# Cross-attention and FP4 feed-forward: quantization blocks laid out adjacent, f16 scales in pairs, gating of two token tiles moved, all queues reordered

### What is the reference?

```python
x = x + cross_attention(layernorm(x), ctx)      # 16 heads, 77 context rows, float32
x = x + ffn(layernorm(x))

def fp4_quant_dequant(x):                       # blocks of 16 along the last dim
    xb = x.reshape(shape[:-1] + (shape[-1] // 16, 16))
    scale = jnp.maximum(jnp.max(jnp.abs(xb), axis=-1, keepdims=True) / 6.0, 1e-12)
    idx = jnp.searchsorted(_MID, jnp.abs(xb / scale))
    return (_GRID[idx] * jnp.sign(xb / scale) * scale).reshape(shape)

def fp4_linear(x, w):
    return jnp.einsum('bsk,nk->bsn', fp4_quant_dequant(x), fp4_quant_dequant(w))

def ffn(x):                                     # x: .., 512; inner width 1408
    h = jax.nn.silu(fp4_linear(x, w_gate)) * fp4_linear(x, w_up)
    return fp4_linear(h, w_down)
```

### What does the change do?

The host permutation goes: the 16 values of a block are adjacent in memory. Block maxima reduce 16 adjacent elements; the multiplications by a scale repeat one scale 16 times. For the two f16 multiplications each scale is written twice, side by side, in a 32-bit word, and is read as a pair eight times. GpSimd writes these doubled tables, in memory that the reciprocals used, and so first waits until the whole scale group has been divided. For tiles 0 and 1 (12 of 24 gate_up results), ScalarE copies the up part from PSUM with its gain and GpSimd multiplies it with silu; before, VectorE did both in one operation for all tiles. The loads, the transposes and the lists of all five engines have a new order; some weight units are now rounded before the attention starts.

```diff
-GATED_BY_POOL = frozenset()
+GATED_BY_POOL = {(0, 1), (4, 0), (2, 1), (0, 0), (3, 1), (1, 1), (2, 0), (5, 1), (3, 0), (5, 0), (1, 0), (4, 1)}
-def blocks(ap, run):
-    return ap.rearrange("p (g k b) -> p g k b", k=BLK, b=run)
-def per_block(scales, run):
-    return scales.rearrange("p (g b) -> p g b", b=run).unsqueeze(2) \
-        .to_broadcast([P, scales.shape[1] // run, BLK, run])
+def blocks(ap):
+    return ap.rearrange("p (b k) -> p b k", k=BLK)
+def per_block(scales):
+    return scales.unsqueeze(2).to_broadcast([P, scales.shape[1], BLK])
+def in_pairs(ap):
+    return ap.rearrange("p (b k two) -> p b k two", k=BLK // 2, two=2)
+def pair_per_block(words):
+    pairs = words.bitcast(F16).rearrange("p (b two) -> p b two", two=2)
+    return pairs.unsqueeze(2).to_broadcast([P, words.shape[1], BLK // 2, 2])
+def twice(scales):
+    return scales.unsqueeze(2).to_broadcast([P, scales.shape[1], 2])
 def block_maxima(nc, dve, u, n):
-    run = u.runs[n]
-    nc.vector.tensor_reduce(u.amax[n].rearrange("p (g b) -> p g b", b=run),
-                            u.values[n].rearrange("p (g k b) -> p g b k", k=BLK, b=run),
-                            AX.X, ALU.max, apply_absolute_value=True).then_inc(u.amax_done, 1)
+    nc.vector.tensor_reduce(u.amax[n], blocks(u.values[n]), AX.X, ALU.max, apply_absolute_value=True) \
+        .then_inc(u.amax_done, 1)
...
             def w_tables(k):
+                for u in SCALE_GROUPS[k]:
+                    pool.wait_ge(w_units.normed, nth("w_over_scale", u))
...
-                nc.gpsimd.tensor_tensor(tops, w_split[:, 0:size], w_rest[:, 0:size], ALU.subtract) \
+                nc.gpsimd.tensor_tensor(tops, twice(w_split[:, 0:size]), twice(w_rest[:, 0:size]), ALU.subtract) \
...
-                nc.gpsimd.tensor_tensor(rests, scales, tops, ALU.subtract).then_inc(tables_ready[k], 1)
+                nc.gpsimd.tensor_tensor(rests, twice(scales), tops, ALU.subtract).then_inc(tables_ready[k], 1)
...
             def w_high(u):
-                nc.vector.tensor_tensor(blocks(halves_of("w", u, 0), run), blocks(steps_of(u), run),
-                                        per_block(table_of(w_steps_high, u), run), ALU.mult).then_inc(high["w"], 1)
+                nc.vector.tensor_tensor(in_pairs(halves_of("w", u, 0)), in_pairs(steps_of(u)),
+                                        pair_per_block(placed_words(u)[:, 0]), ALU.mult).then_inc(high["w"], 1)
             def w_low(u):
-                nc.vector.tensor_tensor(blocks(halves_of("w", u, 1), run), blocks(steps_of(u), run),
-                                        per_block(table_of(w_steps_low, u), run), ALU.mult).then_inc(low["w"], 1)
+                nc.vector.tensor_tensor(in_pairs(halves_of("w", u, 1)), in_pairs(steps_of(u)),
+                                        pair_per_block(placed_words(u)[:, 1]), ALU.mult).then_inc(low["w"], 1)
...
 # ScalarE's list, twelve such pairs
+            silus(2, 0)
+            ups(2, 0)
 # GpSimd's list, twelve such calls
+            gated_by_pool(2, 0)
+            gated_by_pool(0, 0)
 # SyncE's list: the first loads
+            load_u(2)
+            load_x(0)
             load_ctx()
-            load_x(0)
-            load_x(1)
             load_wk()
+            load_u(5)
+            load_x(1)
 # VectorE's list: its start
+            w_maxima(2)
+            w_inverse(2)
             x_statistics(0)
+            x_minus_mean(0)
+            w_round(2)
+            w_rounded(2)
+            w_maxima(5)
             x_statistics(1)
```

More of the change, by code:

```diff
@@ new lines @@
+    "gated": ((0, 2), (1, 2), (0, 3), (2, 3), (2, 2), (4, 2), (4, 3), (5, 3), (3, 3), (3, 2), (1, 3), (5, 2)),
+    "gated_by_pool": ((2, 0), (0, 0), (4, 1), (4, 0), (2, 1), (0, 1), (3, 0), (5, 1), (3, 1), (1, 0), (5, 0), (1, 1)),
+    "h_bound": (0, 2, 4, 3, 1, 5),
+    "h_factors": (0, 2, 4, 3, 1, 5),
+    "h_high": (0, 2, 4, 3, 1, 5),
+    "h_inverse": (0, 2, 4, 3, 1, 5),
+    "h_low": (0, 2, 4, 3, 1, 5),
+    "h_maxima": (0, 2, 4, 3, 1, 5),
+    "h_over_scale": (0, 2, 4, 3, 1, 5),
+    "h_round": (0, 2, 4, 3, 1, 5),
@@ L254, with __init__ @@
 class Units:
-    def __init__(self, kind, values, runs, amax, rec, gain, sems):
-        self.kind, self.values, self.runs, self.amax, self.rec, self.gain = kind, values, runs, amax, rec, gain
+    def __init__(self, kind, values, amax, rec, gain, sems):
+        self.kind, self.values, self.amax, self.rec, self.gain = kind, values, amax, rec, gain
         self.amax_done, self.div_done, self.rec_done, self.normed = sems[0:4]
@@ L313, in over_scale @@
     pool.wait_ge(u.rec_done, u.nth("inverse", n))
[L314 to L315 removed]
+    nc.gpsimd.tensor_tensor(blocks(u.values[n]), blocks(u.values[n]), per_block(u.rec[n]), ALU.mult) \
         .then_inc(u.normed, 1)
@@ L415, in program, with units @@
             at += width
-        def units(kind, values, runs, gain):
+        def units(kind, values, gain):
             counts = [v.shape[1] // BLK for v in values]
@@ L423, in units @@
             else:
-                amax, rec = [sb(f"{kind}_{n}", [P, sum(counts)]) for n in ("amax", "rec")]
+                amax = sb(f"{kind}_amax", [P, sum(counts)])
+                rec = w_words[:, 0, :] if kind == "w" else sb(f"{kind}_rec", [P, sum(counts)])
             sems = [sem(f"{kind}_{n}") for n in
@@ L429, in units @@
                             for t in (amax, rec)]
-            return Units(kind, values, runs, amaxes, recs, gain, sems), amax
+            return Units(kind, values, amaxes, recs, gain, sems), amax
         def flat(ap):
@@ L479, in steps_of, with words_of, placed_words @@
         def steps_of(u):
-            size = w_units.values[u].shape[1]
-            home = squares_of("w", u) if u in STEPS_IN_PSUM else w_units.values[u]
-            return home.bitcast(F16)[:, 0:size]
-        def table_of(table, u):
-            return table[:, u * UW // BLK:u * UW // BLK + w_units.values[u].shape[1] // BLK]
+            return w_units.values[u].bitcast(F16)[:, 0:w_units.values[u].shape[1]]
+        def words_of(u):
+            return w_words[:, :, u * UW // BLK:u * UW // BLK + w_units.values[u].shape[1] // BLK]
+        def placed_words(u):
+            if u not in PLACED:
+                return words_of(u)
+            count = w_units.values[u].shape[1] // BLK
+            return sq_ps[:, SQUARES["words", u][0], 0:2 * count].rearrange("p (part b) -> p part b", part=2)
         def squares_of(kind, n):
@@ L744, in w_tables @@
             def w_tables(k):
-                scales, tops, rests = [group_columns(t, k) for t in (w_amax, w_steps_high, w_steps_low)]
+                scales, *words = [group_columns(t, k) for t in (w_amax, w_words[:, 0, :], w_words[:, 1, :])]
+                tops, rests = [w.bitcast(F16).rearrange("p (b two) -> p b two", two=2) for w in words]
                 size = scales.shape[1]
+                for u in SCALE_GROUPS[k]:
+                    pool.wait_ge(w_units.normed, nth("w_over_scale", u))
                 if k > 0:
@@ L833, in _ @@
             h_times_scale(0)
+            h_times_scale(2)
+            h_low(0)
+            h_over_scale(4)
+            gated_by_pool(3, 1)
+            h_low(2)
+            gated_by_pool(1, 0)
             h_over_scale(3)
-            h_low(0)
-            h_times_scale(2)
-            h_over_scale(4)
-            h_low(2)
+            gated_by_pool(5, 0)
+            h_times_scale(4)
+            gated_by_pool(1, 1)
+            h_low(4)
             h_over_scale(1)
             h_low(3)
-            h_times_scale(4)
-            h_low(4)
             h_over_scale(5)
@@ L1013, in _ @@
             warm()
+            product_k()
+            turn_x(0)
             turn_x(1)
-            product_k()
-            turn_x(2)
-            turn_x(0)
-            product_v()
-            queries(0, 0)
             queries(0, 1)
             turn_x(3)
+            queries(0, 0)
+            turn_x(2)
+            product_v()
+            queries(1, 0)
             spread_v()
             queries(1, 1)
+            scores(0, 0)
+            turn_largest(0)
+            turn_largest(1)
@@ L1039, in _ @@
-            scores(2, 0)
             weigh_values(0, 0)
             scores(2, 1)
+            turn_probs(0, 1, 0)
+            scores(1, 2)
+            weigh_values(0, 1)
+            turn_probs(1, 1, 1)
+            scores(2, 2)
+            turn_probs(1, 1, 0)
+            scores(3, 1)
+            weigh_values(1, 1)
+            turn_att(0)
+            scores(2, 0)
+            out_product(0)
+            turn_probs(2, 0, 1)
+            scores(3, 0)
             turn_probs(1, 0, 1)
             turn_probs(1, 0, 0)
-            weigh_values(0, 1)
@@ L1072, in _ @@
             out_product(3)
+            gate_up(2, 0)
+            gate_up(0, 0)
+            gate_up(4, 0)
+            gate_up(4, 1)
             gate_up(2, 1)
             gate_up(0, 1)
-            gate_up(4, 1)
-            gate_up(2, 0)
-            gate_up(0, 0)
```

(362 more changed lines are left out.)

579 lines of the change are left out of this document (198 added, 381 removed), and 47 rows, old and new, of tables (FILL_ORDER, HALF_ORDER, SILU_ORDER, SQUARE_ORDER).

### Where does the old version spend its time?

One profiled execution on the slowest core, in us unless ns is written; L12 is line 12 of the kernel. 1 busy time (PEld: TensorE's weight loads), 2 busy tenths in 40 slices (PEclk: granted clock), 3 DMA queues, 4 the chain that ended last, 5 costly groups with the idle time before them and its releaser, 6 DMA issues. The chain is left out here.

```text
span 221.6 us, 2711 instructions; the slowest of 8 cores (216.0 to 221.6 us)
## 1 busy us (share of the span) xinstructions
PE 178.0 (80%) x809; PEld 107.5 (49%) x809; DVE 184.1 (83%) x255; ACT 111.8 (50%) x274; POOL 108.8 (49%) x78
## 2 busy tenths in 40 slices
PE   6349994999799887794899796999698767898493
PEld 6349583988578445551344332444244433343141
DVE  0140999979998989999999999899889999989513
ACT  2050355538979994933387363336485446252200
POOL 5020059997960430065465034425937994854400
PEclk9955899569999999559999999999799999999889
DMA  6999999500001245914624879700000496673724
GB/s 69 283 365 305 339 299 206 230 0 3 0 3 36 59 99 104 242 33 95 142 49 99 191 163 279 172 0 1 3 0 0 95 186 145 148 175 68 173 58 189
DMA packets 54582, 28.28 MB, mean 128 GB/s; under 512 B 50779, under 2 KB 50907, under 8 KB 54056
## 3 DMA queue, kind: packets, MB, share of 16 engines
q1 hardware_dynamic: 54280, 28.11, 50.6%
q10 hardware_dynamic: 288, 0.00, 0.1%
HBM read 14.48 MB, written 1.05 MB: 70 GB/s over the span
## 5 line engine op out<-in xcount | busy, mean ns | idle before, releaser
L985 PE MATMUL tp<-gu,xT 128*128 128x512 f16 (+1 forms) x288 | 60.2, 368 | 11.9 <-DVE w_raw L1627 7.6
L314 POOL TENSOR_TENSOR w_raw<-w_raw,w_rec 128x1024 f32<-128x1024 f32 (+1 forms) x17 | 38.7, 2295 | 32.0 <-DVE w_rec L309 32.0
L985 PEld LDWEIGHTS tp<-gu,xT 128*128 128x128 f16 x288 | 27.9, 99 | 44.1 <-issue 13.3
L321 ACT ACTIVATE sq<-w_raw 128x1024 f32<-128x1024 f32 (+1 forms) x23 | 22.8, 993 | 21.5 <-DVE w_raw L332 8.9
L283 DVE TENSOR_REDUCE w_amax<-w_raw 128x64 f32<-128x1024 f32 (+1 forms) x17 | 31.6, 1873 | 1.1 <-DMA w_raw<-in_ffn_w 1.0
L1000 PE MATMUL sc<-dnT,gu 128*128 128x512 f16 x99 | 24.1, 394 | 5.1 <-DMA dnT<-half 2.9
L326 DVE SCALAR_TENSOR_TENSOR w_raw<-sq,w_raw 128x1024 f32<-128x1024 f32 (+1 forms) x23 | 26.8, 1165 | 1.5 <-ACT sq L321 1.5
L332 DVE SCALAR_TENSOR_TENSOR w_raw<-sq,w_raw 128x1024 f16<-128x1024 f32 (+3 forms) x21 | 24.1, 1150 | 0.1
L1000 PEld LDWEIGHTS sc<-dnT,gu 128*128 128x128 f16 x99 | 9.7, 100 | 17.9 <-issue 4.4
L1518 DVE TENSOR_TENSOR half<-w_raw,w_steps_high 128x1024 f16<-128x1024 f16 (+1 forms) x17 | 17.1, 1005 | 1.4 <-POOL w_steps_low L757 1.3
L972 PE MATMUL tp<-wo,aT 128*128 128x512 f32 x32 | 16.8, 672 | 1.1 <-ACT aT L1131 1.1
(11 more groups left out here) (113 smaller groups left out, 292.4 us busy)
## 6 DMA issues: line engine op xcount, KB each, us to landing
w_raw<-in_ffn_w SPq DMA_DIRECT2D x16, 512.0 KB, 17.8
x_res<-in_x SPq DMA_DIRECT2D x2, 512.0 KB, 9.2
dnT<-in_wkT SPq DMA_DIRECT2D x1, 1024.0 KB, 11.6
gu<-in_wqT SPq DMA_DIRECT2D x1, 1024.0 KB, 14.0
dnT<-in_wvT SPq DMA_DIRECT2D x1, 1024.0 KB, 15.2
wo<-in_woT SPq DMA_DIRECT2D x1, 1024.0 KB, 20.9
out<-x_res SPq DMA_DIRECT2D x4, 256.0 KB, 2.0
gu<-half SPq DMA_TRANSPOSE x17, 3.8
```

The costliest lines, as they stand in the source:

```text
L314: nc.gpsimd.tensor_tensor(blocks(u.values[n], u.runs[n]), blocks(u.values[n], u.runs[n]), per_block(u.rec[n], u.runs[n]), ALU.mult) \
L321: nc.scalar.activation(sq, u.values[n], ACT.Square, scale=ROUND_K ** 0.5).then_inc(u.squared, 1)
L985: last = nc.tensor.matmul(bank_of(name)[:, 0:width], yT[:, a, c, t * P:(t + 1) * P], gu[:, units_[0]:units_[-1] + 1, w, :, c * P:(c + 1) * P],
```

### How fast was the old version?

| | |
|---|---|
| time, median of 3 runs | 223.06 us (222.38 to 223.63) |
| time of the profiled execution | 223.43 us |
| span of the profiled core (slowest of 8; 216.0 to 221.6) | 221.6 us |
| TensorE matmul busy | 178.0 us (80%) |
| VectorE busy | 184.1 us (83%) |
| ScalarE busy | 111.8 us (50%) |
| GpSimd busy | 108.8 us (49%) |
| read from HBM | 14.48 MB |

### Did it help?

New time over old: 0.9402, so faster.

The kernel after takes 0.9402 of the time of the kernel before (95% interval 0.9336 to 0.9468), that is 13.4 us less than its 223.33 us (11.9 to 14.8 us less); the two clean executions took 209.27 and 210.36 us.

The account below looks back on a forecast made before the run. VectorE was taken to set the pace. Front maxima 2, early rounding 3, later maxima 10 and gating 5, less 3 for held-up multiplications, gave 17 us; TensorE takes back 3, leaving 14: from 223 to 209 us, between 201 and 219.

Parts of the forecast that it names:

- Cost of a maximum: VectorE's block maximum over 1024 values: 1.23 us when adjacent, in place of 1924 to 1994 ns; 17 us saved in all.
- VectorE's total: VectorE's busy time over the kernel: 184 us, less 22 for maxima and gating, with 3 lost to held-up multiplications.
- The front stretch: Between 20 and 40 us, loads keep DMA engines 98% busy; of 7 us saved on maxima there, 2 count.
- Gating, 5 us: Gate_up results: ten gatings of 467 ns and two short ones leave VectorE, worth 5 us.
- held-up multiplications: VectorE's f16 multiplications: median stays 694 ns, but a busier GpSimd may hold up more, costing 3 us.
- Rounding units early, 3 us: Between 20 and 40 us: freed VectorE time is used to round some units early, worth 3 us more.
- GpSimd 11 us more work: GpSimd gets twelve products and doubled tables, perhaps 11 us; it is half idle between 120 and 140 us.
- TensorE as the next limit: TensorE, already busy 16.14 of 20 us between 120 and 140 us, becomes the limit and takes back some 3 us.
- For the maxima it counted 12 us: Cheaper VectorE maxima: 2 us counted between 20 and 40 us and 10 us behind that stretch.

Follow-up runs that it names:

- whole layout alone: Kernel before, own lists and gating, but adjacent blocks, paired f16 scales and doubled tables: no clean execution, span of undisturbed dies 207.3 us beside 219.1.
- everything but the layout: Kernel after with its lists and moved gating, but strided blocks and plain f16 scale tables: ratio 0.9898 to the kernel before, span 216.8 us.
- the gating put back: Kernel after, but all 24 gatings on VectorE, the twelve copies and GpSimd products gone: ratio 0.9423 to the kernel before, 210.26 and 211.10 us.
- GpSimd's part of the layout alone: Kernel before, but GpSimd's multiplications repeat one scale over 16 adjacent values, maxima and halves still strided: ratio 0.9894, 219.15 to 220.92 us.

### Why was the prediction right?

The forecast was 209 us, between 201 and 219; the ratio puts the kernel at 210 us. The main cause is the one it named: VectorE set the pace, and a block maximum over 1024 values fell from 1.92 us to 1.21 us when its 16 values became adjacent. With that alone changed in the old kernel the time fell to 0.9608, 8.7 us of the 13.4. With the whole layout alone, the median span of a die's four cores fell from 219.1 to 207.3 us; with everything but the layout it only fell to 216.8. The sum came out in part by luck all the same: one step misread the profile, two terms were too large and one cause was missing.

**Cost of a maximum: right.** The estimate of 1.23 us came from reductions over adjacent scores (634 ns for 462, 469 ns for 308). Measured: 1.21 us. From the forms over 1024 and 512 values, one element costs 1.04 ns adjacent ((1207 - 673) / 512), 1.67 ns at 128 bytes apart ((1894 - 1040) / 512, with the median of the eleven gate and up units) and 1.82 ns at 32 bytes apart ((1994 - 1064) / 512, hidden values). The Trainium skill, page "SBUF — State Buffer", section "Specifications (TRN2)", gives SBUF lines of 16 bytes of which an access pattern wants at least two hits for full bandwidth. By that rule reads 32 or 128 bytes apart pay, and the traces agree.

**VectorE's total: right, by other terms.** Forecast 184 - 22 + 3 = 165 us; measured 166.2 us on core 3, where it had been 184.6. The maxima gave what was forecast (46.9 to 29.4 us on core 3, forecast 17 us less). The gating gave 1.6 us in place of 5, while with the layout alone the total was 165.1 us already. The new lists put some back: four steps of one element per partition grew from 0.8 to 3.2 us together.

**The front stretch: wrong reading, and it came out by luck of the new lists.** The prediction said that between 20 and 40 us the DMA engines are 98% busy, so cheaper maxima end little earlier there, and of 7 us saved it counted 2. Nearer 5 than 7 us lie there: seven of the block maxima start before 40 us on core 7. In the old lists the layout brought the first softmax 5.0 us forward (47.8 to 42.8). A row of the kernel before had said so: over all sixteen large weight maxima VectorE waited for its loads for 1.0 us on core 7, and for at most 2.6 us on any core. The DMA engines were full, but ahead of VectorE; with the cheap maxima of the layout alone the wait was 4.0 to 5.4 us on cores 4 to 7, and only then did loads begin to limit. Up to 1.5 us of the 5.0, on half of the cores, was TensorE's: it idled for values that VectorE writes between its maxima, and the 40 products after that took 5.1 us longer on core 7, where the granted clock was 0.66 in place of 1.00 between 36 and 42 us. In the new lists the gain up to the first softmax is only 0.8 to 2.6 us, near the 2 us counted. There the last chain of core 3 runs over a load, which ends at 26.2 us, and then over TensorE, with no maximum on it; but that is a trait of the new order, and the rows that the prediction read are of the old one.

**Gating, 5 us: failed.** Moving twelve gatings to ScalarE and GpSimd took 4.9 us of gating off VectorE, but its busy time differs by 1.6 us (167.8 with the gating put back, 166.2 after on core 3), most of the rest because the f16 multiplications stretched from 28.3 to 30.4 us beside a busier GpSimd. The time did not move: 210.26 and 211.10 us with all gating on VectorE in the new lists, 209.27 and 210.36 us without. With strided blocks, when VectorE was scarcer, the same move was worth 1.9 us of span. The forecast's 3 us for held-up multiplications had the right sign against the kernel with the gating put back (2.1 us measured); against the kernel before, whose multiplications took 31.5 us, they took no longer. So the forecast counted 5 less 3, or 2 us, and 0.3 us of span came.

**Rounding units early, 3 us: too much.** The new lists alone, strided and with all gating on VectorE, brought 0.4 us of span, not to be told from zero; together with the cheap layout 1.9 us (207.3 to 205.4, four and six dies). The early rounding was not tried apart from the rest of the new order.

**GpSimd: missed.** The forecast gave GpSimd 11 us more work. That work came: the products took 9.8 us and the doubled tables 3.4 us more. But its busy time hardly moved (108.9 to 109.6 us on core 3), as each division became 0.41 us cheaper (2.36 to 1.95). With GpSimd's part of the layout alone it was busy 12.8 us less and the time fell to 0.9894, 2.4 us. The division stands between VectorE's two passes over a unit, so it may have been partly on the path; but VectorE's busy time fell as well in that run, from 184.6 to 180.2 us, and which of the two brought the gain was not separated. Why this access pattern is cheaper on GpSimd was not isolated: its values were read in adjacent runs before as well.

**TensorE as the next limit: seen.** On core 3 it is busy 39.56 of 40 us between 120 and 160 us after; on core 7 before it had been busy 33.62 (16.14 + 17.48). The chain that ended last runs through its gate_up products from 124.5 to 144.2 us on core 3 after. How many us that took back was not measured by itself.

So the forecast of 14 us matches the 13.4 us in this way. For the maxima it counted 12 us less 3 that TensorE takes back, and 8.7 came with the maxima alone. Too large were the gating (2 us net, 0.3 measured) and the early rounding (3 us, 0.4 to 1.9 for the whole new order), and against them stood GpSimd's cheaper multiplications (2.4 us), which the forecast had at nothing.

### What carries over to other kernels?

Whether cheaper work will end earlier is told by the idle time before that work, not by how busy the DMA engines are: a consumer that waited 0 to 2.6 us for its loads in a whole kernel was not limited by them, though the DMA engines were 98% busy. Lay data out so that the reductions of the scarcest engine read adjacent values, and check every other engine that reads the same layout. When two changes relieve the same engine, don't add their worths: once the maxima had freed VectorE, moving its gating brought 0.3 us of span, where it had brought 1.9. And when one engine's work gets cheaper, look at the busy time of its neighbours: with cheaper multiplications on GpSimd alone, VectorE's busy time fell by 4.4 us.

### What did the runs show of the hardware?

The layout of a reduction's inner axis decides its rate on VectorE: 1.82 ns an element at 32 bytes apart, 1.67 ns at 128 bytes apart, 1.04 ns adjacent, in float32.

An f16 multiplication stays fast when its scale is repeated in pairs: a median of 683 ns for 1024 values, as with plain tables read in runs of 8 or 32 (694 ns), against 1.2 us for the float32 passes. This fits the condition that the Trainium skill, page "VectorE: DVE Perf Modes", section "Mode 2×_1P — pack two bf16 into one 32-bit read", names for that mode: 16-bit values, unit step, 4-byte alignment.

A tiny instruction on VectorE can take as long as a large one on GpSimd. On core 3 after, the multiplication of one element per partition took 1.88 us and ended as a division on GpSimd ended:

```profile
93.30 2.18 POOL L320 TENSOR_TENSOR w_raw<-w_raw,w_words 128x1024 f32<-128x1024 f32 x1
...
93.62 1.88 DVE L1646 SCALAR_TENSOR_TENSOR y_nmean<-y_mv,y_rstd 128x1 f32<-128x1 f32 x1
```

Its four instances average 802 ns here, 803 ns with the gating put back and 207 ns in the kernel before, and ScalarE waited 3.02 us for this one. The long ones among VectorE's f16 multiplications look the same: the one of 2411 ns before (median 694) started at 188.63 us, while GpSimd worked on one instruction from 188.36 to 190.49 us, and ended 0.55 us after it. The Trainium skill, page "SBUF — State Buffer", section "Who interferes with whom", says that a VectorE instruction with two inputs in SBUF contends with a GpSimd instruction that reads SBUF; the traces agree, and where an order of calls puts such a small step on the chain, it inherits the GpSimd instruction's length.
